# Graph attention: both one-hots from the codes, a padded table, and slots by need

### What is the reference?

```python
q = (x @ Wq + bq); k = (x @ Wk + bk); v = (x @ Wv + bv)      # each (6250, 8, 16)
scores = sum(q[dst] * k[src], -1) * 16 ** -0.5 + (edge @ We + be)
e = exp(scores - segment_max(scores, dst)[dst])
probs = e / (segment_sum(e, dst) + 1e-10)[dst]
agg = segment_sum(probs[:, :, None] * v[src], dst)
out = layernorm(x + agg @ Wo + bo)
```

### What was edited?

The k and v table is padded to whole groups of 128 rows. The table's writes have the queue's later transfers behind them: the store of the codes and the load of `dst_chk` wait until the table is written, and the gathers wait for the codes' store only where they overwrite the codes' home in `kv_buf`. Both one-hots of a slot now come from the codes: TensorE makes them side by side in one PSUM bank (two more matmuls with the operands exchanged), and ScalarE copies both with one Relu; the Abs per tile is gone. The left-over sums have columns of their own and are taken in the slot of the turn of the aggregate, ahead of it. A block has as many slots as it or the block before has steps, at least four, so the schedule's last slots are fewer.

```diff
+    SPACE = [SLOT if b == 0 else max(GS[b], GS[b - 1], 4) for b in range(NB)]
+    BASE = [sum(SPACE[:b]) for b in range(NB + 1)]
...
-    NBUF, XBUF, CBUF, QBUF = 3, 7, 2, 3
+    NBUF, XBUF, CBUF, QBUF = 3, 7, 4, 3
...
-    GROUPS += [(n, 1, min(P, N - n), False) for n in range(N // (QUAD * P) * QUAD * P, N, P)]
+    GROUPS += [(n, 1, P, False) for n in range(N // (QUAD * P) * QUAD * P, N, P)]
+    NR = GROUPS[-1][0] + GROUPS[-1][1] * P
...
-        onehot = sb("onehot", [P, 2, QUAD * W])
-        onehot_t = sb("onehot_t", [P, 2, QUAD * W])
+        hots = sb("hots", [P, 2, 2, QUAD * W])
...
         def left_over(b):
-            return ps_a[(b - 1) % 2][0:1, 0:WV]
+            return ps_a[(b - 1) % 2][0:1, WV:2 * WV]
...
+        SLOT_OF = {BASE[b] + g: q for q, (b, g) in enumerate(STEPS)}
+        BACK_SLOT_OF = {BASE[b + 1] + LAG + g: q for q, (b, g) in enumerate(STEPS)}
+
         def step_in(v):
 
-            b, g = divmod(v, SLOT)
-            return FIRST[b] + g if 0 <= b < NB and g < GS[b] else None
+            return SLOT_OF[v] if v in SLOT_OF else None
+
+        def step_back(v):
+
+            return BACK_SLOT_OF[v] if v in BACK_SLOT_OF else None
 
         def chain(v, offset):
 
-            b, g = divmod(v - SLOT - offset, SLOT)
-            return b if 0 <= b < NB and g == 0 else None
+            return BASE.index(v - offset) - 1 if v - offset in BASE[1:] else None
+
+        def ahead(v, offset, latest):
+
+            for b in range(NB):
+                if v == BASE[b + 1] - min(offset, SPACE[b] - latest):
+                    return b
 
         def at_node(v, offset):
 
-            return chain(v, LAG + SLOT + offset)
+            for b in range(NB):
+                if v == BASE[b + 1] + LAG + GS[b] + offset:
+                    return b
 
         def steps_over(b, upto):
 
             return FIRST[b] + sum(1 for t0, _ in STEP[b] if t0 < upto)
 
-        SLOTS = range(SLOT * (NB + 2) + LAG + 9)
+        SLOTS = range(BASE[NB] + LAG + GS[NB - 1] + 9)
+
+        def hots_in(v):
+
+            return step_in(v + 1), step_back(v)
+
+        HOT_SLOTS = [v for v in range(-1, SLOTS[-1]) if hots_in(v) != (None, None)]
+        HOTS_TO = {v: i + 1 for i, v in enumerate(HOT_SLOTS)}
+
+        def steps_to(v):
+
+            return sum(1 for u in SLOT_OF if u <= v)
+
+        def steps_back_to(v):
+
+            return sum(1 for u in BACK_SLOT_OF if u <= v)
...
+            for i in range(STAGES):
+                sync.wait_ge(s_table[i], TABLE_DONE[i])
+            sync.dma_start(chk_i, dst_chk).then_inc(s_chk, 16)
             sync.wait_ge(s_rowcode, ROWCODE["rest"])
             sync.dma_start(code_table.rearrange("k (r e) -> r k e", e=ROW), row_code).then_inc(s_codetable, 16)
-            sync.wait_ge(s_staged, len(HALVES))
-            sync.dma_start(chk_i, dst_chk).then_inc(s_chk, 16)
             sync.dma_start(dst_i[:, :], dst_blk).then_inc(s_dst, 16)
...
             def gather(b):
                 for g, (t0, t1) in enumerate(STEP[b]):
+                    if b == 0 and t0 < CODE_HOME[1] and t1 > CODE_HOME[0]:
+                        pool.wait_ge(s_codetable, 16)
...
-            pool.wait_ge(s_codetable, 16)
+            pool.wait_ge(s_rowcode, ROWCODE["rest"])
             gather(0)
...
-            def copy_bynode(q):
-                b, g = STEPS[q]
-                n = (STEP[b][g][1] - STEP[b][g][0]) * W
-                act.wait_ge(s_bynode, q + 1)
-                if q >= 2:
-                    act.wait_ge(s_byedge, q - 1)
-                act.activation(onehot_t[:, q % 2, 0:n], ps_t[:, 0:n], ACT.Relu, bias=1.0).then_inc(s_copied, 1)
-
-            def build_onehot(q):
-                b, g = STEPS[q]
-                t0, t1 = STEP[b][g]
-                if q >= 2:
-                    act.wait_ge(s_onehot, q - 1)
-                for u in range(t0, t1):
-                    column = FIRST_TILE[b] + u % 2 * HALF[b] + u // 2
-                    one = act.activation(distance[:, q % 2, (u - t0) * W:(u - t0 + 1) * W], iota_n[:, 0:W],
-                                         ACT.Abs, bias=neg_rel[:, column:column + 1])
-                one.then_inc(s_distance, 1)
-                act.wait_ge(s_distance, q + 1)
-                if q >= 2:
-                    act.wait_ge(s_summed, q - 1)
-                act.activation(onehot[:, q % 2, 0:(t1 - t0) * W], distance[:, q % 2, 0:(t1 - t0) * W], ACT.Relu,
-                               bias=1.0, scale=-1.0).then_inc(s_onehot, 1)
+            def copy_hots(v):
+                act.wait_ge(s_matched, HOTS_TO[v])
+                if steps_to(v - 1) >= 1:
+                    act.wait_ge(s_byedge, steps_to(v - 1))
+                if steps_back_to(v - 2) >= 1:
+                    act.wait_ge(s_summed, steps_back_to(v - 2))
+                sizes = [0 if q is None else (STEP[STEPS[q][0]][STEPS[q][1]][1] - STEP[STEPS[q][0]][STEPS[q][1]][0]) * W
+                         for q in hots_in(v)]
+                if sizes == [QUAD * W] * 2:
+                    one = act.activation(hots[:, v % 2, :, :].rearrange("p k n -> p (k n)"), ps_t[:, :], ACT.Relu, bias=1.0)
+                else:
+                    for k in range(2):
+                        if sizes[k]:
+                            one = act.activation(hots[:, v % 2, k, 0:sizes[k]], ps_t[:, k * QUAD * W:k * QUAD * W + sizes[k]],
+                                                 ACT.Relu, bias=1.0)
+                one.then_inc(s_copied, 1)
...
-                    if chain(v, 11) is not None and chain(v, 11) >= 1:
-                        scale_carry(chain(v, 11))
+                    if at_node(v, 3) is not None and at_node(v, 3) + 1 < NB:
+                        scale_carry(at_node(v, 3) + 1)
...
-            def match_bynode(q):
-                b, g = STEPS[q]
-                t0, t1 = STEP[b][g]
-                if g == 0:
-                    pe.wait_ge(s_code[b % CBUF], 32 * (b // CBUF + 1))
-                if q >= 1:
-                    pe.wait_ge(s_copied, q)
-                pe.matmul(ps_t[:, 0:(t1 - t0) * W], node_code[:, :], codes[:, b % CBUF, t0 * W:t1 * W],
-                          start=True, stop=True).then_inc(s_bynode, 1)
-
-            def spread_q(q):
+            def match(v):
+                bynode, byedge = hots_in(v)
+                if HOTS_TO[v] >= 2:
+                    pe.wait_ge(s_copied, HOTS_TO[v] - 1)
+                if bynode is not None:
+                    b, g = STEPS[bynode]
+                    t0, t1 = STEP[b][g]
+                    if g == 0:
+                        pe.wait_ge(s_code[b % CBUF], 32 * (b // CBUF + 1))
+                    one = pe.matmul(ps_t[:, 0:(t1 - t0) * W], node_code[:, :], codes[:, b % CBUF, t0 * W:t1 * W],
+                                    start=True, stop=True)
+                if byedge is not None:
+                    b, g = STEPS[byedge]
+                    t0, t1 = STEP[b][g]
+                    for k in range((t1 - t0) // 2):
+                        one = pe.matmul(ps_t[:, QUAD * W + k * P:QUAD * W + (k + 1) * P],
+                                        codes[:, b % CBUF, t0 * W + k * P:t0 * W + (k + 1) * P], node_code[:, :],
+                                        start=True, stop=True)
+                one.then_inc(s_matched, 1)
...
-                    one = pe.matmul(sums(b)[own, :], onehot[:, q % 2, u * W:(u + 1) * W], wv[:, q % 2, u, :],
+                    one = pe.matmul(sums(b)[own, :], hots[:, (v - 1) % 2, 1, u * W:(u + 1) * W], wv[:, q % 2, u, :],
...
             def leave_over(b):
                 pe.wait_ge(s_sums, b)
-                pe.wait_ge(s_yin, b)
...
             def turn_aggregate(b):
                 pe.wait_ge(s_agg, b + 1)
+                pe.wait_ge(s_carried, min(b + 1, NB - 1))
...
+                match(-1)
                 for v in SLOTS:
+                    if at_node(v, 3) is not None and at_node(v, 3) + 1 < NB:
+                        leave_over(at_node(v, 3) + 1)
```

More of the change, by code:

```diff
@@ L84, in graph_attention @@
     XCHUNK = 2 * QUAD * P
-    XCHUNKS = [(0, min(N, QUAD * P))] + [(lo, min(N, lo + XCHUNK)) for lo in range(QUAD * P, N, XCHUNK)]
+    XCHUNKS = [(0, min(NR, QUAD * P))] + [(lo, min(NR, lo + XCHUNK)) for lo in range(QUAD * P, NR, XCHUNK)]
     ctx = ExitStack()
@@ L96, in sem @@
             return ctx.enter_context(nc.semaphore(name))
-        kv_table = nc.dram_tensor("kv_table", [N, KV], F32).ap()
+        kv_table = nc.dram_tensor("kv_table", [NR, KV], F32).ap()
         far_table = nc.dram_tensor("far_table", [ENDS, SEQ], F32).ap()
@@ L116, in graph_attention @@
         node_hi = sb("node_hi", [P, 1], BF16)
-        onehot = sb("onehot", [P, 2, QUAD * W])
-        onehot_t = sb("onehot_t", [P, 2, QUAD * W])
+        hots = sb("hots", [P, 2, 2, QUAD * W])
         edge_f = sb("edge_f", [2 * EF, 2, EPAIRS * P])
         terms_t = sb("terms_t", [P, EPAIRS // EGROUPS * P])
-        distance = sb("distance", [P, 2, QUAD * W])
         src_i = sb("src_i", [P, NT], I32)
```

(74 more changed lines are left out.)

### Where does the old version spend its time?

The page is one execution under the profiler, slowest core; times in us unless marked ns, Lnnn a source line. Parts: engine busy times, 40 slices in busy tenths (PEclk is TensorE's granted clock), DMA queues, the critical chain, the costliest instruction groups (busy, mean ns, idle before and its releaser), DMA issues.

```text
span 2059.8 us, 31555 instructions
## 1 busy us (share of the span) xinstructions
PE 1462.6 (71%) x8917; PEld 921.5 (45%) x8917; DVE 1324.6 (64%) x3136; ACT 868.4 (42%) x3368; POOL 1505.4 (73%) x1578
## 2 busy tenths in 40 slices
PE   5566777776767677776768677776776777777866
PEld 4344444444444444443545444443444444444443
DVE  5366666666666666666666576666666666666665
ACT  0134434444444444343434444444444343434444
POOL 4777777777777777777777777777777777777770
PEclk8555656566655655556555565557566555656565
DMA  8644454544444454545454444444454445454440
GB/s 300 195 128 130 129 153 129 152 130 150 132 137 144 130 152 129 153 129 154 129 153 129 152 130 147 134 135 147 130 152 129 152 130 153 129 153 130 140 118 9
DMA packets 115442, 290.31 MB, mean 141 GB/s; under 512 B 45751, under 2 KB 53676, under 8 KB 108228
## 3 DMA queue, kind: packets, MB, share of 16 engines
q0 software_dynamic: 75072, 205.10, 34.2%
q1 hardware_dynamic: 37484, 76.51, 11.3%
q10 hardware_dynamic: 2712, 6.67, 0.9%
HBM read 276.51 MB, written 11.64 MB: 140 GB/s over the span
## 4 chain that ended last, share of the span: by engine, by line
POOL 71%; issue 23%; PE 3%; DVE 1%; DMA 1%; ACT 1%; ACTq 0%; POOLq 0%; DVEq 0%
POOL kv_buf L491 71%; PE q_banks L1077 1%; DMA kv_table<-kv_buf 1%; PE ps_a L1150 0%; ACT distance L557 0%; PE ps_t L1077 0%; PE ps_w L1077 0%; DMA bias_row<-in_L_gnn_bv 0%; DMA kv_buf<-kv_table,src_i 0%; PE q_banks L1114 0%; DVE ps_s L853 0%; DVE wv L793 0%; ACT onehot L563 0%; PE ps_a L1202 0%; DVE seq_b L859 0%
## 5 line engine op out<-in xcount | busy, mean ns | idle before, releaser
L491 POOL DMA_INDIRECT kv_buf<-kv_table,src_i x1564 | 1486.4, 950 | 496.7 <-issue 475.2
L1114 PE MATMUL q_banks<-q_blk,onehot_t 64*128 64x128 f32 x3128 | 432.9, 418 | 489.5 <-DVE prod L772 484.9
L772 DVE TENSOR_TENSOR prod<-q_banks,kv_buf 128x512 f32<-128x512 f32 (+1 forms) x392 | 269.4, 687 | 656.9 <-issue 544.2
L1114 PEld LDWEIGHTS q_banks<-q_blk,onehot_t 64*128 64x128 f32 x3128 | 334.7, 288 | 603.6 <-issue 600.4
L548 ACT ACTIVATE onehot_t<-ps_t 128x256 f32<-128x256 f32 (+1 forms) x392 | 148.7, 379 | 961.8 <-PE ps_t L1100 960.6
L1150 PE MATMUL ps_a<-wv,onehot 128*64 128x136 f32 x3128 | 416.4, 412 | 68.4 <-ACT onehot L563 67.0
L557 ACT ACTIVATE distance<-iota_n,neg_rel 128x64 f32<-128x64 f32 x1564 | 416.3, 342 | 0.0
L1150 PEld LDWEIGHTS ps_a<-wv,onehot 128*64 128x64 f32 x3128 | 264.9, 199 | 161.3 <-ACT onehot L563 98.0
L783 DVE TENSOR_REDUCE score<-prod 128x32 f32<-128x512 f32 (+1 forms) x392 | 265.9, 678 | 6.1 <-issue 0.2
L793 DVE TENSOR_TENSOR wv<-kv_buf,ps_w 128x512 f32<-128x512 f32 (+1 forms) x392 | 264.8, 676 | 7.0 <-PE ps_a L1150 4.8
L563 ACT ACTIVATE onehot<-distance 128x256 f32<-128x256 f32 (+1 forms) x392 | 163.0, 416 | 12.4
(11 more groups left out here) (140 smaller groups left out, 1292.2 us busy)
## 6 DMA issues: line engine op xcount, KB each, us to landing
edge_f<-in_edge_blk SPq DMA_DIRECT2D x55, 1024.0 KB, 6.3
kv_buf<-kv_table,src_i POOLq DMA_INDIRECT x1564, 2.8
kv_table<-kv_buf ACTq DMA_DIRECT2D x12, 512.0 KB, 5.9
xt_blk<-in_x_t SPq DMA_DIRECT2D x114, 32.0 KB, 4.7
out<-y_out SPq DMA_DIRECT2D x114, 32.0 KB
kv_buf<-in_x_perm SPq DMA_DIRECT2D x5, 512.0 KB, 7.9
codes<-code_table SPq DMA_DIRECT2D x108, 10.5 KB
code_table<-kv_buf SPq DMA_DIRECT2D x1, 1344.0 KB, 7.0
```

The lines of the kernel that those rows point to most:

```text
L491: pool.indirect_dma_start(kv_buf[:, b % NBUF, t, :], None, kv_table, bass.IndirectOffsetOnAxis(ap=src_i[:, column:column + 1], axis=0)).th ...
L772: dve.tensor_tensor(prod[:, q % 2, 0:n * D].rearrange("p (k j d) -> p j k d", j=2, d=D), q_banks[:, :, 0:n // 2 * D].rearrange("p j (k d) ...
L1114: one = pe.matmul(ps_q[j][:, k * D:(k + 1) * D], onehot_t[own, q % 2, k * P:(k + 1) * P], q_blk[own, b % QBUF, :], start=True, stop=True)
```

### How fast was the old version?

| what | before |
|---|---|
| median of three | 2063.01 us |
| profiled execution | 2061.62 us, span 2059.8 us |
| mean granted clock of TensorE | 0.601 |
| busy PE / DVE / ACT / POOL | 1462.6 / 1324.6 / 868.4 / 1505.4 us |
| the chain that ended last | POOL 71%, issue 23%, PE 3% |

### What was expected?

GpSimd's 1564 gathers were taken to bound the whole middle, 1963 us untouched. From 2063 us, 6.5 us off ahead of the first gather and 12 us behind the last gave 2044.5 us, between 2037 and 2051 us.

### Did it help?

New time over old: 0.9966, so close to no change.

The change took the kernel from 2062.71 us to 2055.84 us (medians of nine; 2054.91 to 2056.65). The ratio to the kernel before is 0.9966, interval 0.9956 to 0.9976: 6.9 us faster.

What follows compares the result with a forecast made beforehand.

Steps and rivals of the forecast that it cites:

- 12 us behind the last: Tail after the last gather: some 6 us from schedule and ScalarE, 1 us from last steps, 4 to 5 us from left-over sum.
- The start: Ahead of the first gather: putting the padded table writes first takes 6 to 7 us off the last write's 11.20 us.
- the same kind of write: Table writes before the first gather: a median of 5.9 us, set against the last write's 11.20 us.
- The middle: Between first and last gather: 1963 us untouched; TensorE gains about 3 us a block but stays below the gathers.
- the strongest rival: In the middle: TensorE's clock falls from 0.60, a block takes 36 us instead of 35, about 2100 us; slower 0.03.
- The shorter schedule: In the tail: last block's maxima move from slot 399 to 396; with a lighter ScalarE, some 6 us earlier.
- The early left-over sum: In the tail: the last block's left-over sum, taken right after the last sums, comes 4 to 5 us sooner.
- The one-hots by codes: Each step: ScalarE loses four distances and a Relu (1.5 us); TensorE gets two more matmuls, about 0.4 us.
- the 6 us ahead of the maxima: Tail before the last block's maxima: fewer slots and ScalarE's lighter steps together bring them some 6 us earlier.
- 1 us behind them: In the tail: the last three steps lose another 1 us.

### Why was the prediction wrong?

It named the side and the places, but summed 18.5 us where 6.9 us came: 6.5 us ahead of the first gather, which came, and 12 us behind the last, which did not. Below, the tail is the time from the start of the last gather to the end, and "by need" is the change's schedule, in which a block that needs four slots gets four and not seven.

**The main cause.** The kernel is faster because the first gather starts sooner, at 35.9 and 37.0 us in two runs in place of 44.75 us, with 1564 gathers behind it that run at a fixed pitch to the end. The kernel before with the padded table and the new order of the transfers alone took 2057.38 us against 2064.46 us, ratio 0.9963, and the whole change has 0.9966 and 0.9970. The whole change with the old order took 2065.56 us against 2066.27 us, ratio 0.9996. Everything else in the change nets to nothing.

**The start: right.** The forecast was 6 to 7 us from the table's last write. The write fell from 11.20 to 3.52 us, 7.7 us, and the first gather came 8.8 us sooner; 1.1 us of that is an earlier start of the write and may be chance, as the same kernel run again began it 1.1 us later. But the gathers took 1.8 us more: two of them, at 41.3 and 48.8 us, while the moved transfers were under way or just over, lasted 2.19 and 1.56 us where one takes 0.95. Two readings behind the 6 to 7 us were off. The codes' store did not share the engines with that write, as it had landed at 31.2 us, before the write began at 32.69 us; the two loads of dst did. And the 5.9 us that stood for "the same kind of write" is the median of twelve writes of 512 KB, where the last one has 106 KB; taken as it stands it gives 11.20 - 5.9 = 5.3 us and not 6 to 7. That the sum came near is in part luck. With the old order and the padding kept, the write took 8.95 us: the order is worth some 5.4 us of it and the padding 2.3 us.

**The middle: right on the time, wrong on the direction of the load.** The gathers went on bounding it (952 ns each, 950 before). TensorE was to gain 3 us of work a block, and the strongest rival was that its clock would fall. The added matmuls took 140.1 us, 2.5 us a block, as forecast; but the clock rose, from 0.60 to 0.67, and TensorE's busy time fell from 1462.6 to 1385.7 us with 782 more matmuls.

**The shorter schedule: the step that failed.** With the lighter ScalarE it was to bring the last block's maxima 6 us forward and shorten the tail by as much. They did come forward, from 20.7 to 15.3 us behind the last gather's start (2027.10 - 2006.4, 2014.58 - 1999.3). The tail did not follow. Once the gathers are over no slot is waited for, so an empty slot costs nothing, and taking three away only moves the last block's chain ahead of work that was behind or under it. With seven slots put back into the whole change the tail fell from 53.8 to 48.7 us: the shorter schedule lengthens it by 5.1 us. The last exponentials start 27.1 us behind the last gather either way, since by need ScalarE first copies the one-hots of the block before and then waits for that block's carry; and then 10.3 us pass to the last sum in place of 6.1 us, with the block before's last sum and the rows of the block before that in between. TensorE's clock was lower there by need (0.50 against 0.64), but it is not the main cause: with seven slots and the left-over sums taken late it was 0.50 as well, and the tail 49.1 us.

**The early left-over sum: the other step that failed.** 4 to 5 us were forecast; taking it late again, with seven slots, changed the tail by 0.4 us (48.7 to 49.1 us). TensorE works in the order of its program, and what uses the sum, the addition of the carry, stood behind the rows of the block before all the same. The forecast also misread the chain: the sums it took as the last, ending at 2040.8 us, were those of the step before the last; the last ended at 2042.4 us.

**The one-hots by codes: right, and the only part of the tail that paid.** The forecast counted ScalarE's five instructions a step in the 6 us ahead of the maxima and as 1 us behind them. Alone they are worth 4.0 us of tail with seven slots (53.1 to 49.1 us: 2.5 us ahead of the last exponentials, 1.5 us behind), 3.5 us by need (57.3 to 53.8 us), and 3.6 us in the medians (2057.38 to 2053.80 us). With seven slots the two kernels also differ in the bookkeeping that came with the change, the columns of the left-over sums and the codes in four buffers. The one-hots gave back about what the shorter schedule took, which is why the tail stands at 53.8 us where it was 53.4 us. That these two cancel is chance: nothing in the change ties one to the other.

### What carries over to other kernels?

Where one engine runs at a fixed pitch from its first instruction to its last, only what lies ahead of the first and behind the last can move: measure both, and take the transfers that nobody waits for out of the way of the one that the first instruction waits for. In a drained pipeline a slot costs only the work in it, so making a schedule shorter is a reordering: ask what each moved instruction now stands in front of, and follow a result to its consumer in the consuming engine's order before counting its earlier start as time. When several parts of a change share a stretch, undo them one at a time: here 5 us more and 4 us less looked like nothing.

### What was not expected of the hardware?

- TensorE's granted clock over the span rose from 0.60 to between 0.66 and 0.68 in every kernel whose two one-hots come from the codes, and in the whole change the mean of one spreading matmul fell from 418 to 384 ns. With the second one-hot back on ScalarE it was 0.64, and with the start of the change alone 0.61. What raises it was not settled.
- The same 1564 gathers took between 1961.6 and 1967.0 us from first to last, with medians of one between 946 and 949 ns: 3 ns each are 4.7 us over the kernel, as much as most parts of this change are worth. The start and the tail of a span are free of it; a median is not.
